# Expert attention with another look-ahead table, and the next pair's weights split two slots earlier

## The chip, the cores and the metric

The kernel runs on the 8 cores of one Trainium2 chip, with one program for all. A core has its own engines: TensorE (PE), VectorE (DVE), ScalarE (ACT), GpSimd (POOL) and SyncE (SP, which here only issues DMAs). The cores don't talk to each other: a batch belongs to two cores, and both compute all of its tokens up to the last feed-forward stage, where each takes its own half. The metric is the device time of the slowest core, in microseconds (us), as the median over runs.

## The reference, cut to what matters

Two layers of adaptive layer norm with attention and feed-forward parts, on 4 batches of 1024 tokens of width 128:

```python
x = x + ga * selective_scan(h)          # layer 0, 32 heads, sequential in the reference
x = x + gb * expert_attention(h)        # layer 0, 8 heads, 8 experts
x = x + ga * attention(h)               # layer 1, 16 heads
x = x + gb * attention_and_moe(h)       # layer 1
```

The part in question is the second line. Per head, a token's values come from the one expert that its gate picks, and so does its output matrix:

```python
gm = one_hot(argmax(gates)) * gates
values = einsum('bhne,ehdk,bnd->bhnk', gm, value_experts, x)
attn = softmax(causal(q @ k.T * SCALE))
out = einsum('bhne,ehkd,bhnk->bhnd', gm, output_experts, attn @ values)
```

The third line is the same attention without experts. The functions that the change touches serve both.

## The kernel before, in words

**Rounds and slots.** `att_pe`, `att_act`, `att_pool`, `att_dve` and `att_sp` write one instruction stream for each engine, first for the expert attention (`moe` true, 4 rounds), then for the plain attention (8 rounds). A round is a pair of heads. It has 16 slots u: slot u is key block j = u // 2 (128 keys) of head h = u % 2 of the pair. In slot u PE computes the scores of that block for all later queries (`scores`, L1500 and L1501, L1504 for the mask), ACT takes their exponential into `Pq` (`e{u}`, L1673), and PE, in odd slots, multiplies the block that is two behind with the values (`weighted`, L1528). POOL adds the exponentials of a block into `acc` (`a{u}`, L1764 for the first, L1768 for the others), from which PE forms the row sums of a round in slot 1 of the next (`tail`, L1540; then ACT L1653 and L1658, DVE L1854).

**Look-ahead.** The scores already hold the row maximum, so a round can start only when the maxima of its pair are known. They are computed a round ahead, between the slots' own work, as items that a table places: `SLOTS` gives for each slot three parts, separated by bars: before `scores`, after it, and after `weighted`. `OPENING` gives the order of the items of round 0, ahead of all slots. The items:
- `qk{h}`: PE projects queries and keys of head h (L644 to L646, two halves in two banks), ACT evicts them (L1635, L1636), DVE splits off the low parts (`ql`, L1819, L1822). `twice` and `dup` are copies on ACT (L1644, L1647).
- `x{h}{i}{f}`: PE multiplies query block i with a half f of the keys (L1480, L1483), DVE takes the row maxima (L1835). After a head's last one DVE joins two halves (`M`, L1800).
- `last{h}`: PE transposes the maxima (L1442), DVE writes them into `QB` (`R{h}`, L1803). Scores of head h in the next round wait for that.
- `V{c}{h}`: PE projects token block c through all 8 experts (L644 to L646), DVE multiplies with the gates into a product buffer (L1845), and for odd c POOL adds the eight up (L1727, L1729, L1731; in the opening for every c), for even c DVE (L1809). A minus sign means that the item is for this round and not for the next. There are two product buffers, one for odd and one for even c (the opening has two more), and a DVE product waits until the one before it in its buffer is summed.

Every item on PE that needs a PSUM bank takes banks 6 and 7 in turn, in slots 8 to 13 banks 2 and 4 too, and waits until DVE has read what was in it (`bank_free`). The engines run their streams in order, so an item that waits holds all behind it on its engine.

**The weights of the next pair.** SP loads the weights of round r when round r - 2 no longer needs its buffer (`att_sp`). TensorE works on them as a rounded part and a rest. `round_weights` on ACT writes the rounded part of `wqk` (L1598) and, for experts, of `wv` (L1600); `rest_of_weights` on POOL subtracts it (L1606, L1608). In round p, ACT does this for round p + 2 at the end of slot 12 and POOL at the end of slot 13. The `qk` items of round p + 2, in slot 0 of round p + 1, wait for POOL's part (`w_pool`, step `lo`), and so do the `V` items behind them. For rounds 0 and 1 it is done before the rounds, so the expert attention does it in rounds 0 and 1 only, the plain attention in rounds 0 to 5.

Of the kernel before, what the change touches and what calls it, by code (L numbers as in the profile page):

```python
# [107 lines left out]
def adaln_kernel(nc, A, out, parts_dram):  # L108
# [5 lines left out]
    with ctx:  # L114
# [10 lines left out]
        def bank(i, n=1):  # L125

            return PS[:, i:i + n, :].rearrange("p a b -> p (a b)")
# [1032 lines left out]
        def by_pool(item, h, r):  # L1160

            return item[0] == "V" and (item[1:2] in ("1", "3", "5", "7") or (len(item) > 1 and (item, h, r) in FIRST[True]))

        def steps_of_slot(text):

            def step(token):
# [7 lines left out]

        SLOTS = {
            True: (
                " | qk1 qk0 | twice0",
                " | V10 V00 x010 | V60- x000",
                " | x020 twice1 | V21-",
                " | V20- x040 | x041 x030",  # L1180
                " |  | V30- V40- dup0",
                " |  | ",
                "x060 V50 |  | x050 x061",
                " | x051 V61- x070 | V70",
                "x100 x110 x151 | x130 x071 V11 V01 x120 | ",
                "V31 |  | x140 V41",
                " | x170 | x150",
                " |  | x161",
                " | last0 V51 | ",
                "x171 dup1 | x141 | ",  # L1190
                "x160 |  | ",
                "V71 |  | last1",
            ),
            False: (
# [17 lines left out]
        }  # L1212
        OPENING = {
# [4 lines left out]
            ),  # L1218
            False: (
                "qk0 qk1 x040 twice0 twice1 x020 dup1 x010 x050 x030 x000 V0 dup0 x041 x141 x170 x140 x110 "  # L1220
# [6 lines left out]
        def steps_in(moe, p, u, part=None):  # L1227

            parts = PLAN[moe][u] if part is None else [PLAN[moe][u][part]]
            return [(what, h, p + ahead) for steps in parts for what, h, ahead in steps if p + ahead < ROUNDS[moe]]  # L1230
# [364 lines left out]
        def round_weights(act, S, r):  # L1595

            act.wait_ge(S.dma[r % 2], (r // 2 + 1) * 32)
            last = act.activation(wqk_hi[:, r % 2], wqk_both[:, r % 2], ACT.Copy)  # L1598
            if S.moe:
                last = act.activation(wv_hi[:, r % 2], wv_both[:, r % 2], ACT.Copy)  # L1600
            last.then_inc(*S.w_act.step("hi"))
# [21 lines left out]
        def att_act(act, moe):  # L1623

            S = mo if moe else at
# [23 lines left out]
            def tail(r, p):  # L1649

                act.wait_ge(*S.t_pe.upto("sum", r))
                act.wait_ge(*S.t_dve.before("n", r))
                act.activation(rs, bank(0, 2), ACT.Ln).then_inc(*S.t_act.step("ln"))  # L1653

            def reciprocal(r):

                act.wait_ge(*S.t_act.upto("ln", r))
                act.activation(rs, rs, ACT.Exp, scale=-1.0).then_inc(*S.t_act.step("r"))  # L1658

            def body(r, p, par, behind):  # L1660

                for u in range(2 * NT):
                    j, h = u // 2, u % 2
                    act.wait_ge(*S.s_pe.upto(f"s{u}", r))
                    if j >= 2:
                        act.wait_ge(*S.s_pe.upto(f"p{j - 2}", r))
                        act.wait_ge(*S.added(u - 4, r))
                    else:
                        act.wait_ge(*S.added(12 + u, r - 1))
                        if moe and r == 0:  # L1670
                            for step, _, _ in [step for step in FIRST[moe] if step[0][0] == "V" and step[1] == 1][-2:]:
                                act.wait_ge(*(S.v_pool.upto(f"a{step}1") if by_pool(step, 1, 0) else S.m_dve.upto(f"sum{step}1")))
                    act.activation(Pq[:, j % 2, h, P * j:T], bank(2 + 2 * h, 2)[:, P * j:T], ACT.Exp).then_inc(*S.s_act.step(f"e{u}"))  # L1673
                    if u == 1 and behind:
                        tail(*behind)
                    if u == 2 and behind:
                        reciprocal(behind[0])
                    maxima(steps_in(moe, p, u))
                    if u == 12 and p + 2 < S.n:
                        round_weights(act, S, p + 2)  # L1680
                act.wait_ge(*S.s_pe.upto(f"p{NT - 1}", r))
                act.activation(O[:, bass.ts(p, 1)].rearrange("k a t -> k (a t)"), bank(0, 2), ACT.Copy).then_inc(*S.s_act.step("o"))

            def end(r, p):

                tail(r, p)
                reciprocal(r)

            att_rounds(act, S, maxima, body, end, moe and (lambda: turn_act(act)))
            if moe:  # L1690
                for r in range(2):
                    round_weights(act, at, r)

        def att_pool(pool, moe):

            S = mo if moe else at
# [42 lines left out]
            def body(r, p, par, behind):  # L1739

                for u in range(2 * NT):
                    j, h = u // 2, u % 2
                    if moe:
                        if S.in_pool("a", u, r):
                            add(u, j, h, r)
                    else:
                        diagonal = Pq[:, j % 2, h, P * j:P * j + P]
                        pool.wait_ge(*S.s_act.upto(f"e{u}", r))
                        pool.affine_select(out=diagonal, in_=diagonal, compare_op=ALU.is_ge, fill=0.0, base=0, pattern=[[1, P]],  # L1749
                                           channel_multiplier=-1).then_inc(*S.s_pool.step(f"m{u}", r))  # L1750
                        if S.in_pool("a", u - 1, r):
                            add(u - 1, (u - 1) // 2, 1 - h, r)
                    maxima(steps_in(moe, p, u))
                    if u == 13 and p + 2 < S.n:
                        rest_of_weights(pool, S, p + 2)
                if not moe and S.in_pool("a", 2 * NT - 1, r):
                    add(2 * NT - 1, NT - 1, 1, r)

            def add(u, j, h, r):

                pool.wait_ge(*S.weighed(u, r))
                if j == 0:
                    pool.wait_ge(*S.t_pe.upto("sum", r - 1))
                    pool.tensor_tensor(acc[:, h], Pq[:, 0, h], one_col.to_broadcast([P, T]), ALU.mult  # L1764
                                       ).then_inc(*S.s_pool.step(f"a{u}", r))
                else:
                    pool.wait_ge(*S.s_pool.upto(f"a{u - 2}", r))
                    pool.tensor_tensor(acc[:, h, P * j:T], acc[:, h, P * j:T], Pq[:, j % 2, h, P * j:T], ALU.add  # L1768
                                       ).then_inc(*S.s_pool.step(f"a{u}", r))
# [887 lines left out]
```

## Time and profile before

| | us |
|---|---|
| median of 3 runs | 1360.17 (1356.47, 1360.17, 1360.48) |
| the profiled execution | 1356.99 |
| its span, on the slowest core (core 7) | 1355.5 |
| the other cores' spans | 1341.3 to 1351.6 |
| opening of the expert attention, about | 478 to 517 |
| its rounds 0, 1, 2, 3, from | 517, 567, 619, 671 |
| its output stage, about | 706 to 799 |
| the eight rounds of the plain attention, about | 837 to 1103 |

Times within the profile count from the start of core 7's span. A row of the timeline has start, length, engine, line, operation, output and inputs; a bracket at its end is the time that the engine idled before it, and the instruction that ended this. A row of the waits sums such idle time.

### The profile page before, as it was taken

The page shows a single profiled execution, that of the slowest core. Times are in us where ns is not written, and L with a number is a line of the kernel's source. Part 1 is how long each engine was busy: PE and PEld are TensorE (multiplying, and loading weights), DVE is VectorE, ACT ScalarE, POOL GpSimd, SP SyncE. Part 2 cuts the span into 40 slices and gives each one's busy share as a digit, 9 for nine tenths or more (in the row PEclk, how much of TensorE's full clock was granted, in tenths as well). Part 3 has the DMA queues.
Part 4 walks back from the last instruction along what each step waited for, and adds up shares of the span by engine and source line. Part 5 has one row for each costly group of instructions (what it writes and reads, how often), then busy time and mean ns, then how long its engine had stood idle before and what let it go on. Part 6 is the DMA issues. An engine that isn't in the chain of part 4 may idle for free.

```text
span 1355.5 us, 21020 instructions; the slowest of 8 cores (1341.3 to 1355.5 us)
## 1 busy us (share of the span) xinstructions
PE 1159.1 (86%) x5880; PEld 665.8 (49%) x5880; DVE 902.2 (67%) x1343; ACT 665.7 (49%) x889; POOL 634.9 (47%) x630
## 2 busy tenths in 40 slices
PE   5769999989998777898989977999999986798867
PEld 2546767666666454555533335555555542122123
DVE  4878888878786387787764446666767644677222
ACT  4446666565756433435330024666666433276723
POOL 7746565555554255776730001778787680000000
PEclk8779999999999878998989987999999798599969
DMA  5000000000000100010000000000000020000000
GB/s 172 14 1 3 3 3 3 3 3 4 2 4 2 40 1 1 21 51 2 1 1 16 28 15 7 7 7 7 7 7 1 1 76 0 0 1 1 1 1 8
DMA packets 8750, 17.82 MB, mean 13 GB/s; under 512 B 3200, under 2 KB 5120, under 8 KB 8096
## 3 DMA queue, kind: packets, MB, share of 16 engines
q1 hardware_dynamic: 8640, 16.47, 3.9%
q8 instruction: 55, 0.90, 0.3%
q14 instruction: 55, 0.45, 0.1%
HBM read 15.81 MB, written 0.66 MB: 12 GB/s over the span
## 4 chain that ended last, share of the span: by engine, by line
PE 57%; DVE 15%; ACT 14%; issue 11%; POOL 2%; DVEq 0%; DMA 0%; ACTq 0%; POOLq 0%
PE PS L1528 6%; PE PS L1583 5%; PE PS L1480 4%; PE PS L1500 4%; PE PS L1501 3%; PE PS L2077 2%; PE PS L644 2%; PE PS L2099 2%; PE PS L1540 2%; PE PS L723 2%; PE PS L2063 2%; PE PS L646 2%; PE PS L645 2%; DVE arena L2212 2%; DVE arena L1835 2%
## 5 line engine op out<-in xcount | busy, mean ns | idle before, releaser
L1673 ACT ACTIVATE arena<-PS 128x1024 f32<-128x1024 f32 (+3 forms) x192 | 124.2, 650 | 198.5 <-PE PS L1501 115.0
L1768 POOL TENSOR_TENSOR arena<-arena 128x896 f32<-128x896 f32 (+6 forms) x154 | 198.6, 1295 | 11.5 <-ACT arena L1673 11.0
L1835 DVE TENSOR_REDUCE arena<-PS 128x1 f32<-128x512 f32 (+3 forms) x288 | 146.9, 551 | 60.1 <-PE PS L1483 42.6
L1528 PE MATMUL PS<-arena 128*64 128x512 f32 (+3 forms) x576 | 115.5, 507 | 3.2 <-POOL arena L1749 2.5
L1500 PE MATMUL PS<-QA,KA 128*128 128x512 f32 (+3 forms) x288 | 113.9, 401 | 3.4 <-DVE QB L1803 3.3
L1749 POOL TENSOR_SCALAR_AFFINE_SELECT arena<-arena 128x128 f32<-128x128 f32 x128 | 47.3, 371 | 133.1 <-ACT arena L1673 133.0
L1480 PE MATMUL PS<-KA,QA 128*128 128x512 f32 (+3 forms) x288 | 100.1, 410 | 10.1 <-ACT QA L1644 5.3
L1501 PE MATMUL PS<-QB,KB 72*128 72x512 f32 (+3 forms) x288 | 102.9, 358 | 0.0
L2212 DVE TENSOR_REDUCE arena<-PS 128x1 f32<-128x512 f32 x128 | 82.5, 686 | 27.7 <-PE PS L2077 27.1
L2026 POOL TENSOR_TENSOR arena<-arena 128x512 f32<-128x512 f32 x4 | 5.1, 1270 | 169.4 <-ACT arena L2148 169.4
L1075 DVE TENSOR_TENSOR arena<-PS,arena 128x512 f32<-128x512 f32 x64 | 44.1, 689 | 55.2 <-PE PS L723 42.5
L1480 PEld LDWEIGHTS PS<-KA,QA 128*128 128x128 f32 x288 | 56.7, 205 | 46.0 <-issue 42.4
L1500 PEld LDWEIGHTS PS<-QA,KA 128*128 128x128 f32 x288 | 57.8, 201 | 41.8 <-issue 38.3
L2167 ACT ACTIVATE arena<-PS 128x1024 f32<-128x1024 f32 x64 | 64.5, 1025 | 26.8 <-PE PS L2088 26.7
L723 PE MATMUL PS<-arena 128*128 128x256 f32 x256 | 70.8, 399 | 7.2 <-ACT arena L908 4.3
L1893 DVE TENSOR_TENSOR arena<-arena,PS 128x1024 f32<-128x1024 f32 x36 | 43.6, 1221 | 45.2 <-PE PS L1572 37.3
L898 ACT ACTIVATE arena<-PS 128x512 f32<-128x512 f32 x64 | 38.2, 597 | 71.6 <-PE PS L711 58.0
L1583 PE MATMUL PS<-arena 128*128 128x512 f32 x128 | 64.9, 632 | 3.9 <-DVE arena L1893 3.9
L2077 PE MATMUL PS<-arena,scan_w 64*128 64x512 bf16 x128 | 47.8, 433 | 17.5 <-DVE arena L2212 17.3
L556 POOL TENSOR_TENSOR arena<-arena 128x1024 f32<-128x1024 f32 x16 | 38.0, 2373 | 52.7 <-DVE arena L1054 52.7
L1087 DVE SCALAR_TENSOR_TENSOR arena<-arena,PS 64x64 f32<-64x64 f32 x192 | 53.6, 279 | 11.9 <-DVE arena L1087 0.5
L1501 PEld LDWEIGHTS PS<-QB,KB 72*128 72x128 f32 x288 | 57.2, 198 | 4.5
(348 smaller groups left out, 2828.4 us busy)
## 6 DMA issues: line engine op xcount, KB each, us to landing
scan_w<-in_proj SPq DMA_DIRECT2D x3, 1024.0 KB, 14.1
arena<-in_moe_v SPq DMA_DIRECT2D x4, 512.0 KB, 4.4
arena<-in_moe_out SPq DMA_DIRECT2D x4, 512.0 KB, 4.2
scan_w<-in_ffn_experts SPq DMA_DIRECT2D x1, 2048.0 KB, 10.7
scan_w<-in_scan_out SPq DMA_DIRECT2D x1, 1024.0 KB, 18.5
arena<-in_att_qk SPq DMA_DIRECT2D x8, 128.0 KB, 2.1
arena<-in_mod SPq DMA_DIRECT2D x1, 768.0 KB, 8.0
xT<-in_x SPq DMA_DIRECT2D x1, 512.0 KB, 5.2
```

The lines of the kernel that those rows point to most:

```text
L723: last = mm(bank(5)[:, 2 * P * k:2 * P * k + 2 * P], Bro[par][:, P * c:P * c + P], Cblk[:, c].rearrange("n h t -> n (h t)"), start=True, s ...
L1480: last = mm(B[:, 0:k1 - k0], QA[:, par, h, P * i:P * i + P], KA[:, par, h, k0:k1], start=True, stop=not diag, skip_group_check=True)
L1500: mm(o, KA[:, par, h, P * j:P * j + P], QA[:, par, h, q0:q1], start=True, stop=False, skip_group_check=True)
L1501: last = mm(o, KB[0:KR, par, h, P * j:P * j + P], QB[0:KR, par, h, q0:q1], start=False, stop=not (diag and moe), skip_group_check=True)
L1528: last = mm(bank(i)[64 * h:64 * h + 64, q0 - HALF * i:q1 - HALF * i], V1[:, par, j, h, :], Pq[:, j % 2, h, q0:q1], start=(j == 0), stop=(j ...
L1583: last = mm(bank(i), wo_e[:, r % 2, e, :], v2(masked[:, e % 2, :])[i], start=(n == 2), stop=(n == NOUT), skip_group_check=True)
L1673: act.activation(Pq[:, j % 2, h, P * j:T], bank(2 + 2 * h, 2)[:, P * j:T], ACT.Exp).then_inc(*S.s_act.step(f"e{u}"))
L1768: pool.tensor_tensor(acc[:, h, P * j:T], acc[:, h, P * j:T], Pq[:, j % 2, h, P * j:T], ALU.add).then_inc(*S.s_pool.step(f"a{u}", r))
L1835: dve.tensor_reduce(dst, B[:, 0:n], AX.X, ALU.max).then_inc(*S.m_dve.step(name, r))
L2077: mm(bank(6 + h), Qs[g][a][row, P * i:P * i + P], v2(Ks[g][a])[f][row], start=True, stop=True, tile_position=(64 * h, 0)).then_inc(*fm_pe. ...
L2167: act.activation(P4[:, k % 2, 2 * a:2 * a + 2].rearrange("p a t -> p (a t)"), bank(2 + 2 * a, 2), ACT.Exp).then_inc(*fa_act.step(f"e{u}"))
L2212: dve.tensor_reduce(mhalf[:, 2 * a + h, f, i:i + 1], bank(6 + h), AX.X, ALU.max).then_inc(*fm_dve.step(f"x{a}{n}{h}"))
```

## The change

Three things are different. The table `SLOTS` for the expert attention has its items in other slots and parts, with the same items (so the same instructions) for a round. `OPENING` for the expert attention has its items in another order. And the weights are split in slots 10 (ACT) and 11 (POOL) of a round in place of 12 and 13, for both attentions.

```diff
         SLOTS = {
             True: (
-                " | qk1 qk0 | twice0",
-                " | V10 V00 x010 | V60- x000",
-                " | x020 twice1 | V21-",
-                " | V20- x040 | x041 x030",
-                " |  | V30- V40- dup0",
+                " | qk0 qk1 twice0 | ",
+                " | V10 V00 x000 | x010 V60-",
+                " |  | x020 V21- twice1",
+                " | V20- x030 | x040 V30-",
+                "dup0 |  | x041",
+                " | V40- | ",
+                "x060 V50 |  | ",
+                "x050 x061 | x051 V61- x070 | V70",
+                "x130 x151 x100 | x071 V11 | x110 V01 x120",
+                " | V31 | x161 V41",
                 " |  | ",
-                "x060 V50 |  | x050 x061",
-                " | x051 V61- x070 | V70",
-                "x100 x110 x151 | x130 x071 V11 V01 x120 | ",
-                "V31 |  | x140 V41",
-                " | x170 | x150",
-                " |  | x161",
-                " | last0 V51 | ",
-                "x171 dup1 | x141 | ",
-                "x160 |  | ",
+                "x140 x150 |  | x170",
+                " | last0 V51 x171 x160 | ",
+                " |  | dup1",
+                " |  | x141",
                 "V71 |  | last1",
             ),
...
         OPENING = {
             True: (
-                "g00 g10 g20 g30 g40 g50 g60 g70 V01 qk1 dup1 twice1 V11 turn0 x100 x110 x141 x150 qk0 "
-                "twice0 V10 dup0 x020 x000 x030 x041 V31 x010 x120 x140 x051 x171 x151 V50 x061 x050 V51 "
-                "x130 x070 x040 x060 x160 x161 V71 x071 x170 last0 last1 V70 V41 V00 "
+                "g00 g10 g20 g30 g40 g50 g60 g70 V01 qk1 dup1 twice1 turn0 x150 x141 x100 x110 V11 qk0 "
+                "twice0 V10 dup0 x020 x000 x030 x041 V31 x010 x120 x140 x051 x171 x151 x050 V50 V51 x061 "
+                "x060 x071 x070 x130 x040 x170 x160 x161 V71 last0 last1 V41 V70 V00 "
             ),
...
-                    if u == 12 and p + 2 < S.n:
+                    if u == 10 and p + 2 < S.n:
                         round_weights(act, S, p + 2)
...
-                    if u == 13 and p + 2 < S.n:
+                    if u == 11 and p + 2 < S.n:
                         rest_of_weights(pool, S, p + 2)
```

## Rows read from the trace of the kernel before

**Rows 1.** Page of the profile: the engines' busy time, share of the span, instructions.

```profile
PE 1159.1 (86%) x5880; PEld 665.8 (49%) x5880; DVE 902.2 (67%) x1343; ACT 665.7 (49%) x889; POOL 634.9 (47%) x630
```

**Rows 2.** Waits of PE, rounds 0 to 2: total us, times, longest.

```profile
PE PS L644 <- DVE QB L1822: 6.8, 5, 3.1
PE PS L644 <- POOL wv_lo L1608: 3.6, 2, 2.0
```

**Rows 3.** Timeline of PE where rounds 1 and 2 start.

```profile
568.69 0.47 PE L644 MATMUL PS<-h_hi,wqk_hi 128*128 128x512 f32 x1 [1.66 <-POOL wv_lo L1608]
...
569.45 0.39 PE L644 MATMUL PS<-h_hi,wqk_hi 128*128 128x512 f32 x1
...
620.85 0.47 PE L644 MATMUL PS<-h_hi,wqk_hi 128*128 128x512 f32 x1 [1.96 <-POOL wv_lo L1608]
```

**Rows 4.** Timeline of POOL, slots 10 to 13 of round 0.

```profile
558.88 2.66 POOL L1768 TENSOR_TENSOR arena<-arena 128x384 f32<-128x384 f32 x3
562.84 0.73 POOL L1727 TENSOR_TENSOR arena<-arena 128x256 f32<-128x256 f32 x1 [1.30 <-DVE arena L1845]
...
564.59 0.72 POOL L1768 TENSOR_TENSOR arena<-arena 128x256 f32<-128x256 f32 x1
565.27 0.73 POOL L1606 TENSOR_TENSOR wqk_lo<-arena,wqk_hi 128x256 fp32r<-128x256 f32 x1
565.96 2.37 POOL L1608 TENSOR_TENSOR wv_lo<-arena,wv_hi 128x1024 fp32r<-128x1024 f32 x1
```

**Rows 5.** Timeline of ACT, slots 10 to 12 of round 0 and the start of round 1.

```profile
557.20 0.49 ACT L1673 ACTIVATE arena<-PS 128x384 f32<-128x384 f32 x1 [2.18 <-POOL arena L1768]
...
560.54 1.05 ACT L1600 ACTIVATE wv_hi<-arena 128x1024 fp32r<-128x1024 f32 x1
...
569.71 0.59 ACT L1635 ACTIVATE KA<-PS 64x512 fp32r<-64x512 f32 x1 [1.51 <-PE PS L646]
```

**Rows 6.** Timeline of DVE, slots 12 to 15 of round 0: V51, V71, R1.

```profile
562.00 0.69 DVE L1845 TENSOR_TENSOR arena<-PS,arena 128x512 f32<-128x512 f32 x1
...
564.74 0.69 DVE L1845 TENSOR_TENSOR arena<-PS,arena 128x512 f32<-128x512 f32 x1 [0.39 <-POOL arena L1731]
565.46 1.22 DVE L1803 TENSOR_TENSOR QB<-PS,neg_delta 8x1024 fp32r<-8x1024 f32 x1
```

**Rows 7.** Timeline of PE, POOL and ACT at the end of the opening.

```profile
516.70 0.39 PE L1501 MATMUL PS<-QB,KB 72*128 72x512 f32 x1
...
514.61 0.73 POOL L1727 TENSOR_TENSOR arena<-arena 128x256 f32<-128x256 f32 x1 [3.06 <-DVE arena L1845]
...
516.36 0.72 POOL L1727 TENSOR_TENSOR arena<-arena 128x256 f32<-128x256 f32 x1
...
518.25 1.02 ACT L1673 ACTIVATE arena<-PS 128x1024 f32<-128x1024 f32 x1 [21.79 <-POOL arena L1731]
```

**Rows 8.** Timeline of DVE and PE, slots 6 and 7 of round 1.

```profile
595.62 0.69 DVE L1845 TENSOR_TENSOR arena<-PS,arena 128x512 f32<-128x512 f32 x1 [0.57 <-POOL arena L1731]
...
596.45 0.41 PE L1480 MATMUL PS<-KA,QA 128*128 128x384 f32 x1 [0.67 <-DVE arena L1845]
```

**Rows 9.** Timeline of POOL and PE, slots 13 to 15 of the plain attention's round 4.

```profile
1000.77 0.29 POOL L1749 TENSOR_SCALAR_AFFINE_SELECT arena<-arena 128x128 f32<-128x128 f32 x1
...
1002.42 0.65 PE L1528 MATMUL PS<-arena 128*64 128x256 f32 x4
```

**Rows 10.** SP's issue of round 2's weights (timeline); their size and landing (page).

```profile
547.24 0.42 SPq L1143 DMA_DIRECT2D arena<-in_moe_v  x1
...
arena<-in_moe_v SPq DMA_DIRECT2D x4, 512.0 KB, 4.4
```

**Rows 11.** Stretches A:B: length; busy PE, PEld, DVE, ACT, POOL (instructions); PEclk; DMA; GB/s.

```profile
573.90:577.50 3.60, 3.60 (x11) 2.53 (x10) 2.54 (x4) 3.02 (x5) 0.00 (x0) 0.53 0.00 0
...
621.60:628.80 7.20, 6.08 (x16) 3.69 (x15) 4.91 (x8) 4.95 (x9) 1.19 (x3) 0.53 0.00 1
...
670.80:674.70 3.90, 3.10 (x14) 1.11 (x14) 0.34 (x1) 2.05 (x2) 0.92 (x3) 1.00 0.00 0
```

## The prediction

> **What bounds the kernel now.** I read the page's table of engines first: PE is busy for 86% of the span, DVE for 67%, ACT and POOL for about half [rows 1]. So the question is where PE idles in the stretch that the change touches, 478 to 706 us, and the waits of PE answer it. In rounds 0 to 2 of the expert attention (517 to 671) PE waits 6.8 us in five pieces for DVE to empty the banks of the first `qk`, and 3.6 us in two pieces for POOL's rest of the weights, L1608 [rows 2]. The timeline of PE puts the latter at the starts of rounds 1 and 2: PE has finished the scores of slot 0 at 567.03 and 618.89 and idles 1.66 and 1.96 before the first product of `qk` [rows 3]. Between these ends PE is nearly gapless; one wait of 0.67 stands in slot 6 of round 1, and round 2 has one like it [rows 8].
>
> Why POOL is late is in its own timeline: after the adds of slots 10 to 12 it stands 1.30 for DVE's product V51, sums that, adds block 13, and only then, at 565.27, begins the subtraction, 0.73 + 2.37, which ends at 568.33 [rows 4]. ACT's half had long been done: its larger copy ended at 561.59 [rows 5].
>
> **Start of rounds 1 and 2: the split two slots earlier.** In slot 11 POOL comes to the split after a11. The three adds that start at 558.88 take 2.66, the last of them 0.72 (the 256-wide size at 564.59), so a11 ends at 560.8 [rows 4]. ACT does its half right after e10, which ends at 557.69: 1.05 and the small copy, some 1.5 in all, done by 559.2 [rows 5]. Hence the split lies at 560.8 to 563.9, and the weights are ready 3.1 before PE asks. Its cover is POOL's 1.30 idle and the time to the end of the round; if that cover were gone, the whole 3.1 would stand where 1.66 stands now.
>
> What is late next is behind it on POOL: a12 and the sum of V51. They come at 563.9 and 564.6; the three adds of a `V` take 1.75 (564.59 less 562.84, [rows 4]), so V51 is summed at 566.4 instead of 564.6. DVE's V71 needs that buffer and waits for it already today, 0.39 [rows 6]; it now runs 566.5 to 567.2, and R1 (1.22) behind it to 568.4. The first half of the first `qk` takes bank 6 from V71 and the second takes bank 7 from R1, so with 0.2 for the semaphore they start at 567.4 and 568.6, where they start at 568.69 and 569.45 now [rows 3]. Gain 1.3 and 0.85. ACT's first eviction follows 1.0 after the first half, and its third, which needs the second half, comes two evictions of 0.6 later [rows 5], so the first half decides: 1.3. Everything after, DVE's split of `qk` and the second `qk`, hangs on these evictions and moves with them. For round 2 the same chain gives 1.4, as the wait was longer. ACT's e11 starts about 0.9 later than now, but PE needs it first in slot 13, over 3 us on.
>
> Queues the moved work passes: on ACT e11 and e12, on POOL a12, V51 and a13, and nothing on SP. The weights' DMA is issued at 547.24, after V61 in slot 7, whose place hardly moves, and lands after 4.4 at 551.7 [rows 10]; ACT asks for it at 557.7 now. Margin 6, cost 0. If it landed later than that, ACT would hold e11 and with it PE.
>
> **Reordered items in the rounds.** Slot 6 of rounds 1 and 2: DVE's V50 waits 0.57 for POOL's sum of V30, and PE's x061, which needs the bank of V50, waits 0.67 [rows 8]. V30 moves from slot 4 to slot 3, so on POOL it stands ahead of a4, some 1.8 earlier; V50 then starts when DVE reaches it. Gain 0.5 in each of two rounds, bounds 0 and 0.8. Against that, V31 in slot 9 now takes its bank from V11, only three items earlier in DVE's order; I work out a PE wait of about 0.4 per round. It is covered as long as the starts of the next rounds hang on V71 and R1 (above), else it costs 1.2 in three rounds. I take 0.
>
> **The opening.** The exponential of slot 0 waits until POOL has summed the last two products of head 1, V71 and V41, whose buffers share its memory. It starts at 518.25, and PE's scores had ended at 517.09; V41's sum began at 516.36, after V70's at 514.61 [rows 7]. The new order puts V41 ahead of V70, so it has the place at 514.61 and is summed at 516.4. On PE, V41, V70 and V00 follow last1, which waits for M1; on DVE M1 now precedes V71 (0.69, the size in [rows 6]) rather than following it, so PE's scores end about 0.7 earlier, 516.4. The exponential then starts near 516.5. Gain 1.7; it is at least 1.0 if PE gains nothing (517.09 + 0.2), and 0 if V11, now behind the turn, delays the rest by as much. I take 1.7, since DVE is busy without a break there and its work is unchanged.
>
> **Plain attention.** ACT's copy (0.4) falls between e10 and e11, where it idles. POOL's 0.73 (L1606 in [rows 4]) moves ahead of the masks of slots 12 and 13. The later one ends at 1001.06 and PE needs it at 1002.42 [rows 9]; 0.73 fits into 1.36. Six rounds have this pattern, and their other margins are 1.5 to 1.9. Cost 0; with the cover gone, up to 6 x 0.73 = 4.4. Masks 14 and 15 stay where they are.
>
> **Sum.** 1.7 + 1.3 + 1.4 + 2 x 0.5 = 5.4. The profiled execution takes 1356.99 (span 1355.5), 3.2 below the median of the runs shown, two of which lie near 1360.3. From its own time: 1351.6; from the median 1360.17: 1354.8. No other cost is added: the instructions are the same in kind and number.
>
> **The clock.** The granted clock is not in the sum. After the starts of rounds 1 and 2 it is 0.53 for 3.6 and 7.2 us, that is the lower of the two levels (1.2 and 2.4 GHz), each time after PE had stood for much of the time before; where round 3 starts with few gaps it is 1.00 [rows 11]. PE is busy 9.7 in the two stretches, half of which, at most 4.8, would come back at the full level. In the other direction, a stretch as at round 2's start that befell round 1 as well would cost about 1.5.
>
> The Trainium skill, "TensorE: Matmul & The Clock Gate", Part 1, says that the gated clock is the default, that activity releases it and that idleness brings it back. By it the shorter gaps at the starts of rounds would keep the full clock more often; the trace agrees so far as round 3's start goes, and that rival's time is 1351.
>
> **The rivals.**
> 1. The chain moves on and takes the gain: POOL is 1 us later than worked out, so V71 and R1 come when the weights did. Break-even for the second half is a split that starts at 561.7 instead of 560.8. For it: POOL, DVE and PE all run without slack in slots 8 to 12, and the 1.30 was POOL's only idle there. Against: V11 and V31 come to DVE no later than now. Then the starts of rounds give 0, the opening and slot 6 some 2.7: 1357.5.
> 2. The clock comes back too: 5.4 plus some 4 of the 4.8: 1351.
> 3. Slower: V51's sum behind the split. If POOL reaches the split only at 565.3, as it does today, because DVE brings V31 late in slot 9 or ACT's half is held by the DMA, then V51, V71 and R1 end 4.5 later than worked out, and the second half of `qk` starts at 573.1 instead of 569.45. That is 3.6 lost at two starts; with 2.7 gained elsewhere it is 4.5 slower, 1364.7. It decides from a split start of some 563 us, 2.3 after mine.
> 4. The change doesn't do what it says: the weights still end the wait, 1360. Its part is in rival 1's chance.
>
> **How the numbers follow.** About 0.3% (4.1 us) is what a measurement of this kernel can tell from no change. Forecast 1354.8 (1352.5 to 1356.8): 0.47; rival 1 with 4: 0.28; rival 2: 0.15; rival 3: 0.10. Faster than 1356.1 are most of the forecast (0.40), rival 2, and a little of rival 1 (0.02): 0.57. Slower than 1364.3 is most of rival 3: 0.08. The rest, 0.35, is the same. The range leaves out half of rival 2 and most of rival 3: 1348.5 to 1361.5.
>
> **What would show it.** Right: no wait of PE for L1608 in the rounds; L1606 starts near 561 in round 0; V71 on DVE waits over 1.5 for POOL's L1731; the first exponential starts near 516.5; the span from there to the start of round 3's scores is shorter by 3 to 4; no new wait in the plain attention. Wrong: PE's first `qk` waits for R1 or V71 as long as it did for the weights; or PE waits for masks (L1749) six times more; or the stretches at 0.5 grow.

## The result, and the profile after

The changed kernel is slower: 1373.75 us (median of 4 runs, 1371.93 to 1377.24) against 1360.33 for the kernel before, a ratio of 1.0098 with a 95% interval of 1.0066 to 1.0130. The forecast was 1354.8, faster. In some executions the cores of one die, or of both, show a lower granted clock and the time is longer; the ratios and their intervals here and below leave these out, the medians hold all runs.

Most of the time went in one place. The table takes, on each core, the starts of the first exponentials of the rounds (L1673) and of the first maxima of each attention (L1835) as marks, and gives the mean over the 8 cores of the time between two marks, in the profiled execution of each kernel. "Reduced join" is the kernel of experiment e4.

| stretch | before | after | after, reduced join |
|---|---|---|---|
| up to the first maxima of the expert attention | 487.4 | 489.2 | 488.3 |
| its opening, to the first exponential | 27.5 | 26.0 | 25.5 |
| its rounds 0, 1, 2 | 49.5, 51.7, 51.2 | 49.0, 49.9, 48.4 | 49.8, 49.8, 48.4 |
| its round 3 and the output stage | 146.0 | 143.9 | 143.9 |
| opening of the plain attention | 18.8 | 19.0 | 19.1 |
| its rounds 0 and 1 | 68.2 | 67.9 | 67.2 |
| its rounds 2 to 5 | 135.9 | 156.1 | 134.7 |
| its rounds 6 and 7 | 57.1 | 56.9 | 55.1 |
| the rest | 255.0 | 258.5 | 257.7 |

The expert attention gained 8.6 us (325.8 to 317.2 from the second to the fourth line), more than the 5.4 that were forecast. The plain attention, forecast at no change, lost 19.8 (its three lines of rounds). The first and the last line, where the kernels are the same, are 1.8 and 3.5 longer; how much of that is chance can be seen from the kernel of e4, which was profiled twice (e10) and has 257.7 and 256.2 in the last line.

**The expert attention.** Waits of PE from round 0 to the start of round 3, on the slowest core (core 2), which answer [rows 2]:

```profile
PE PS L644 <- DVE QB L1822: 6.8, 8, 2.2
PE PS L1480 <- DVE arena L1845: 1.2, 2, 0.7
```

These are the two largest of six sums. The 1.2 are waits in slot 1 of rounds 0 and 1; the waits of slot 6 [rows 8] are gone, and so is L1608. The starts of rounds 1 and 2 in PE's timeline answer [rows 3]; the exponentials of slot 0 start at 568.84 and 619.10 here:

```profile
569.00 0.47 PE L644 MATMUL PS<-h_hi,wqk_hi 128*128 128x512 f32 x1 [0.31 <-DVE arena L1845]
...
570.24 0.47 PE L644 MATMUL PS<-h_hi,wqk_hi 128*128 128x512 f32 x1 [0.30 <-DVE QB L1803]
...
619.03 0.47 PE L644 MATMUL PS<-h_hi,wqk_hi 128*128 128x512 f32 x1 [0.36 <-DVE arena L1845]
```

And the chain behind it, in the timelines of POOL and of DVE (for [rows 4] and [rows 6]) and of ACT at the end of the opening (for [rows 7]):

```profile
562.55 0.74 POOL L1606 TENSOR_TENSOR wqk_lo<-arena,wqk_hi 128x256 fp32r<-128x256 f32 x1
563.24 2.38 POOL L1608 TENSOR_TENSOR wv_lo<-arena,wv_hi 128x1024 fp32r<-128x1024 f32 x1
```

```profile
568.16 0.69 DVE L1845 TENSOR_TENSOR arena<-PS,arena 128x512 f32<-128x512 f32 x1 [1.83 <-POOL arena L1731]
568.88 1.22 DVE L1803 TENSOR_TENSOR QB<-PS,neg_delta 8x1024 fp32r<-8x1024 f32 x1
```

```profile
520.45 1.03 ACT L1673 ACTIVATE arena<-PS 128x1024 f32<-128x1024 f32 x1 [20.32 <-PE PS L1501]
```

The split lies 3.2 ahead of the exponential, V71 waits 1.83 for POOL's sum of V51, and on this core the bracket of the first exponential now names PE's scores instead of POOL's sums (so it does on 4 of the 8 cores; on the others it is still POOL's L1731).

**The plain attention.** Waits of PE there, first of the kernel before (core 7), then of the changed one (core 2):

```profile
PE PS L1442 <- DVE arena L1800: 5.9, 9, 2.4
PE PS L1528 <- POOL arena L1749: 1.8, 5, 0.5
```

```profile
PE PS L1442 <- DVE arena L1800: 15.5, 7, 3.1
PE PS L1528 <- POOL arena L1749: 1.4, 4, 0.5
```

The wait for masks (L1749), the only one that the forecast weighed, did not grow. The wait of the transposition (`last0`, L1442) for DVE's join of the two halves of the maxima (`M0`, L1800) did. The join handles 128x4 numbers. DVE's timeline in round 2 of the changed kernel, then POOL's in the same stretch, then PE's:

```profile
923.89 4.18 DVE L1800 TENSOR_TENSOR arena<-arena 128x4 f32<-128x4 f32 x1
927.99 1.01 DVE L1835 TENSOR_REDUCE arena<-PS 128x1 f32<-128x256 f32 x2
```

```profile
922.72 1.26 POOL L1768 TENSOR_TENSOR arena<-arena 128x512 f32<-128x512 f32 x1
923.95 0.29 POOL L1749 TENSOR_SCALAR_AFFINE_SELECT arena<-arena 128x128 f32<-128x128 f32 x1
924.21 1.00 POOL L1768 TENSOR_TENSOR arena<-arena 128x384 f32<-128x384 f32 x1
925.18 0.72 POOL L1606 TENSOR_TENSOR wqk_lo<-arena,wqk_hi 128x256 fp32r<-128x256 f32 x1
...
927.33 0.71 POOL L1768 TENSOR_TENSOR arena<-arena 128x256 f32<-128x256 f32 x1
```

```profile
928.22 0.27 PE L1442 MATMUL PS<-ident,arena 128*8 128x128 f32 x1 [3.00 <-DVE arena L1800]
```

The join needs no semaphore here; its wait stands inside its own length, 4.18. It ends at 928.07, when POOL's run of instructions without a pause ends (927.33 + 0.71 = 928.04). The same join in round 3 of the kernel before, DVE's row first, POOL's after it:

```profile
964.06 1.36 DVE L1800 TENSOR_TENSOR arena<-arena 128x4 f32<-128x4 f32 x1
```

```profile
964.38 1.02 POOL L1768 TENSOR_TENSOR arena<-arena 128x384 f32<-128x384 f32 x1
965.34 0.30 POOL L1749 TENSOR_SCALAR_AFFINE_SELECT arena<-arena 128x128 f32<-128x128 f32 x1
965.61 1.00 POOL L1768 TENSOR_TENSOR arena<-arena 128x384 f32<-128x384 f32 x1
```

It got through at 965.42, where POOL went from an add to a mask. In the changed kernel the split stands right behind that add.

What PE does then is in the stretches of core 2 (columns as in [rows 11]); the first is the end of round 2, with the wait of 3.00 in it:

```profile
919.00:929.00 10.00, 7.00 (x42) 3.78 (x42) 9.39 (x11) 2.66 (x7) 9.05 (x14) 1.00 0.01 2
929.00:939.20 10.20, 10.20 (x32) 6.11 (x33) 4.98 (x9) 4.72 (x7) 2.42 (x6) 0.50 0.07 19
939.20:960.00 20.80, 20.80 (x107) 12.35 (x106) 13.40 (x21) 16.14 (x23) 16.26 (x16) 1.00 0.01 2
```

Behind the wait the granted clock is 0.50, the lower of the two levels, for 10.2 us. Whole rounds of the same core, rounds 1 to 4 with it:

```profile
863.70:897.60 33.90, 33.02 (x176) 19.59 (x175) 23.32 (x37) 23.03 (x35) 27.05 (x33) 1.00 0.03 7
897.60:936.80 39.20, 36.12 (x175) 21.11 (x174) 27.08 (x37) 22.95 (x35) 27.11 (x33) 0.90 0.03 8
936.80:976.80 40.00, 36.98 (x175) 22.09 (x174) 27.16 (x37) 23.08 (x34) 27.14 (x33) 0.88 0.02 6
976.80:1018.20 41.40, 38.34 (x175) 22.76 (x174) 27.20 (x37) 23.23 (x35) 27.14 (x33) 0.83 0.02 6
```

A round grows from 33.9 to some 40: 3.0 of it is the wait, the other half is put down to the clock, which e9 below tests.

In rounds 0 to 6 on 8 cores there are 56 joins of head 0 in a profiled execution (round 7 looks ahead to nothing). Of the kernel before 28 took up to 0.5 us, 25 took 1.3 to 1.7, and 3 took 3.5 to 4.3; of the changed one 20, 7 and 29.

### The profile page after: what moved, and what is told of

It is laid out like the page before. It is cut to its first block, busy times and chain, and to the rows that moved or that the text cites. A ratio compares the mean times of both kernels' runs of the same rounds, so it can differ in the third digit from the quotient of the medians.

```text
span 1375.7 us, 20981 instructions; the slowest of 8 cores (1351.0 to 1375.7 us)
## 1 busy us (share of the span) xinstructions
PE 1184.1 (86%) x5841; PEld 685.2 (50%) x5880; DVE 914.0 (66%) x1343; ACT 665.3 (48%) x889; POOL 637.1 (46%) x630
## 4 chain that ended last, share of the span: by engine, by line
PE 63%; DVE 14%; ACT 11%; issue 9%; POOL 1%; DVEq 0%; ACTq 0%; POOLq 0%
PE PS L1528 7%; PE PS L1583 5%; PE PS L1480 4%; PE PS L1500 4%; PE PS L1501 4%; PE PS L644 3%; PE PS L723 3%; PE PS L2077 2%; PE PS L646 2%; PE PS L645 2%; PE PS L2099 2%; PE PS L1540 2%; PE PS L760 2%; DVE arena L2212 2%; PE PS L2063 2%
## 5 line engine op out<-in xcount | busy, mean ns | idle before, releaser
L1673 ACT ACTIVATE arena<-PS 128x1024 f32<-128x1024 f32 (+3 forms) x192 | 124.0, 649 | 216.4 <-PE PS L1501 156.3
L1835 DVE TENSOR_REDUCE arena<-PS 128x1 f32<-128x512 f32 (+3 forms) x288 | 147.2, 551 | 67.1 <-PE PS L1483 47.1
L1528 PE MATMUL PS<-arena 128*64 128x512 f32 (+3 forms) x576 | 119.5, 523 | 3.2 <-POOL arena L1749 2.5
L1749 POOL TENSOR_SCALAR_AFFINE_SELECT arena<-arena 128x128 f32<-128x128 f32 x128 | 47.3, 372 | 155.4 <-ACT arena L1673 155.4
L723 PE MATMUL PS<-arena 128*128 128x256 f32 x256 | 73.8, 413 | 4.8 <-ACT arena L908 2.5
L2077 PE MATMUL PS<-arena,scan_w 64*128 64x512 bf16 x128 | 47.4, 428 | 17.8 <-DVE arena L2212 17.5
## 6 DMA issues: line engine op xcount, KB each, us to landing
scan_w<-in_scan_out SPq DMA_DIRECT2D x1, 1024.0 KB, 17.8
```

The source lines that it names most:

```text
L723: last = mm(bank(5)[:, 2 * P * k:2 * P * k + 2 * P], Bro[par][:, P * c:P * c + P], Cblk[:, c].rearrange("n h t -> n (h t)"), start=True, s ...
L1528: last = mm(bank(i)[64 * h:64 * h + 64, q0 - HALF * i:q1 - HALF * i], V1[:, par, j, h, :], Pq[:, j % 2, h, q0:q1], start=(j == 0), stop=(j ...
L1835: dve.tensor_reduce(dst, B[:, 0:n], AX.X, ALU.max).then_inc(*S.m_dve.step(name, r))
L2077: mm(bank(6 + h), Qs[g][a][row, P * i:P * i + P], v2(Ks[g][a])[f][row], start=True, stop=True, tile_position=(64 * h, 0)).then_inc(*fm_pe. ...
```

## The experiments

Theory A: the join waits for POOL, and the split in slot 11 closes the gap through which it used to slip. The table gives for each run the ratio to the kernel before (with its interval), the joins of head 0 by length in the profiled execution, and the mean over the cores of the plain attention's rounds, from the first exponential of round 0 to the last of round 7.

| run | ratio to before | joins up to 0.5 / 1.3 to 1.7 / 3.5 and more | plain rounds |
|---|---|---|---|
| before | | 28 / 25 / 3 | 261.1 |
| after | 1.0098 (1.0066 to 1.0130) | 20 / 7 / 29 | 280.9 |
| e1, plain split back | 0.9982 (0.9952 to 1.0013) | 25 / 21 / 10 | 266.0 |
| e2, plain split alone | 1.0169 (1.0129 to 1.0209) | 21 / 8 / 27 | 278.9 |
| e3, POOL's part back | 1.0004 (0.9977 to 1.0031) | 23 / 28 / 5 | 262.6 |
| e4, after with the reduced join | 0.9925 (0.9905 to 0.9945) | 56 / 0 / 0 | 257.0 |
| e5, before with the reduced join | 0.9945 (0.9910 to 0.9980) | 56 / 0 / 0 | 257.0 |
| e6, e5 and the expert split | 0.9900 (0.9863 to 0.9937) | 56 / 0 / 0 | 257.1 |
| e7, e5 and the tables | 0.9901 (0.9865 to 0.9937) | 56 / 0 / 0 | 256.9 |
| e8, split between mask and add | 0.9965 (0.9938 to 0.9992) | 20 / 29 / 7 | 264.3 |
| e9, products ahead of `last0` | one run, 1370.36 us | 18 / 7 / 31 | 276.4 |
| e10, e4 again | 0.9866 (0.9835 to 0.9896) | 56 / 0 / 0 | 256.9 |
| e11, e4 with POOL's part in slot 15 | 0.9885 (0.9850 to 0.9919) | 56 / 0 / 0 | 256.7 |

### e1 and e2: the plain split undone, and done alone

e1 takes the changed kernel and puts the plain split back; e2 takes the kernel before and moves that split alone.

```diff
-                    if u == 10 and p + 2 < S.n:
+                    if u == (10 if moe else 12) and p + 2 < S.n:
...
-                    if u == 11 and p + 2 < S.n:
+                    if u == (11 if moe else 13) and p + 2 < S.n:
```

```diff
-                    if u == 12 and p + 2 < S.n:
+                    if u == (12 if moe else 10) and p + 2 < S.n:
...
-                    if u == 13 and p + 2 < S.n:
+                    if u == (13 if moe else 11) and p + 2 < S.n:
```

> The changed kernel, with the plain attention's split back in slots 12 and 13; the expert attention keeps 10 and 11 and its new tables. Theory A (POOL's split in slot 11 of the plain attention closes the gap through which DVE's join of the maxima, L1800, slips between POOL's instructions; PE stands 3 us behind it and the clock falls): joins of head 0 of 3.5 us and more become rare again (3 of 56 rounds before, 28 of 56 after), the plain attention falls by 19.8 us in the mean of the cores, and the expert attention's gain of 8.6 us stays, so about 1351.5. Rival B (the faster expert attention or its new tables bring the clock down later, whatever the plain attention does): low stretches stay in the plain rounds 2 to 6, and the time stays near 1373.

> The kernel before, with only the plain attention's split moved to slots 10 and 11; old tables, the expert attention's split in 12 and 13. Theory A: the plain rounds lose as in the changed kernel, some 20 us in the mean, so about 1380, with joins of 4.2 us in about half of the rounds, each with about 3 us of PE waiting and a low stretch behind it. Rival B: nothing happens, 1360.

e2 settles the place: with nothing else changed, 27 of 56 joins are long and the plain rounds lose 17.8 us. Its time rose as expected: the ratio is 1.0169, and about 1380 us, some 1.015 of the kernel before, was forecast. PE's waits on its slowest core, and one of its rounds there:

```profile
PE PS L1442 <- DVE arena L1800: 13.7, 8, 3.0
```

```profile
901.70:941.40 39.70, 36.62 (x175) 21.51 (x174) 27.06 (x37) 23.01 (x35) 27.07 (x33) 0.88 0.03 8
```

Rival B, that the faster expert attention brings the clock down later, falls with that. e1 undid the loss only in part (the plain rounds fell by 14.9 of the 19.8), and its time missed its expectation: about 1351.5 was expected, 1356.57 came, which can't be told from before. Ten joins were long, nine of them in rounds 1 to 3 of cores 0, 2 and 6, against three in the kernel before. The expert attention's gain is there (317.1 in the mean of the cores); the time is that of the slowest core, and in the profiled execution that is core 2, one that was hit.

### e3: ACT's copy in slot 10, POOL's part in slot 13

```diff
-                    if u == 11 and p + 2 < S.n:
+                    if u == (11 if moe else 13) and p + 2 < S.n:
```

> The changed kernel, with POOL's part of the plain attention's split back in slot 13, while ACT's copy stays in slot 10. Theory A (it is POOL's instruction): like the run with both parts put back, about 1351.5, joins mostly 0.2 to 1.6 us. Rival C (ACT's copy between the exponentials e10 and e11 delays the scores and what hangs on them): the time stays near 1373.

The plain rounds return to 262.6 with ACT's copy still early, so rival C falls: it is POOL's instruction. The median, 1357.58, missed the expected 1351.5. A like reason as in e1 is near, but not shown: 5 joins were long, two of them on the slowest core of the profiled execution, which itself took 1351.09.

### e4 and e5: the join with one input

The two halves of the maxima are written side by side, and the join is a reduction over one input; e4 does this to the changed kernel, e5 to the kernel before.

```diff
-        mcol, mhigh = cv.take(2, NT), cv.take(2, NT // 2)
+        mboth = cv.take(2, 2 * NT); mcol = mboth[:, :, 0:NT]
...
-                        dve.tensor_tensor(mcol[:, h, 4:NT], mcol[:, h, 4:NT], mhigh[:, h], ALU.max).then_inc(*S.m_dve.step(f"M{h}", r))
+                        dve.tensor_reduce(mcol[:, h, 4:NT], mboth[:, h, NT:2 * NT].rearrange("p (f i) -> p i f", f=2), AX.X, ALU.max).then_inc(*S.m_dve.step(f"M{h}", r))
...
-                    dst = mhigh[:, h, i - 4:i - 3] if f else mcol[:, h, i:i + 1]
+                    dst = mboth[:, h, NT + 4 * f + i - 4:NT + 4 * f + i - 3] if i >= 4 else mcol[:, h, i:i + 1]
```

> The changed kernel, split in 10 and 11 everywhere, but DVE's join of the two halves of the maxima is a reduction with one input in place of a maximum of two inputs; the halves lie side by side for it. Theory A in its narrow form (a DVE instruction with two inputs from on-chip memory is what stands behind POOL's instructions, one with one input is not): every join takes under 0.5 us, PE waits for it under 0.2, no low stretches in the plain rounds, about 1350. Rival D (DVE stands behind POOL whatever the form, or the wait has another cause): joins of 4.2 us remain in half of the rounds and the time stays near 1373.

> The kernel before, its join of the maxima done by the reduction with one input. Theory A: the three long joins of its 56 rounds go, and those of 1.3 to 1.6 us with them; the mean of the cores falls by 2.7 us and the slowest core is no longer one that was hit, about 1351. Rival D (the form of the join matters only beside an early split): no change, 1359. Either way this run is the base for the next two, free of long joins.

DVE's row of a join in e4, and POOL's run beside it, as unbroken as before and with the split in slot 11:

```profile
921.42 0.16 DVE L1800 TENSOR_REDUCE arena<-arena 128x4 f32<-128x8 f32 x1
```

```profile
920.21 1.26 POOL L1768 TENSOR_TENSOR arena<-arena 128x512 f32<-128x512 f32 x1
921.43 0.29 POOL L1749 TENSOR_SCALAR_AFFINE_SELECT arena<-arena 128x128 f32<-128x128 f32 x1
921.69 1.00 POOL L1768 TENSOR_TENSOR arena<-arena 128x384 f32<-128x384 f32 x1
922.66 0.72 POOL L1606 TENSOR_TENSOR wqk_lo<-arena,wqk_hi 128x256 fp32r<-128x256 f32 x1
```

All 56 joins take 0.16 to 0.17 us, no plain round from 1 on has a low stretch, and the plain rounds fall to 257.0, 23.9 below the changed kernel and 4.1 below the one before. Rival D falls. e4 changes the operation, the number of inputs from SBUF (the memory that holds the `arena` buffers) and the place of the halves at once. That it is the inputs can be seen in the trace of the kernel before (core 7; instructions, then shortest, median and longest in ns):

```profile
L1845 DVE TENSOR_TENSOR arena<-PS,arena x64: 671/691/693, 483.8 to 691.5; 128x512 f32<-128x512 f32 x64
L1854 DVE TENSOR_TENSOR arena<-arena x12: 1225/2648/2762, 589.6 to 1109.2; 128x1024 f32<-128x1024 f32 x12
```

L1845 is the same kind of instruction as the join, but has one of its inputs in PSUM: on 8 cores it takes 0.67 to 0.69 in all 399 cases in which it overlaps an instruction of POOL. L1854 has both in SBUF, and up to the last exponential it takes 1.22 to 1.23 in the 8 cases without an overlap and 1.30 to 2.76 in the 80 with one.

e4 took 1345.2 us, and again 1343.17 as e10: faster than both kernels. e5 shows that the trap stood in the kernel before too: its plain rounds fell by 4.1 us (2.7 expected), its time by the ratio 0.9945 (1355.7, where 1351 was expected).

### e6 and e7: the expert split and the tables, each on the base of e5

e6 adds the split in slots 10 and 11 of the expert attention to e5, e7 the new `SLOTS` and `OPENING` with both splits in 12 and 13; e4 is both and the plain split.

```diff
-                    if u == 12 and p + 2 < S.n:
+                    if u == (10 if moe else 12) and p + 2 < S.n:
...
-                    if u == 13 and p + 2 < S.n:
+                    if u == (11 if moe else 13) and p + 2 < S.n:
```

> The kernel before with the one-input join, and the expert attention's split in slots 10 and 11; old tables, the plain attention's split in 12 and 13. Theory F (the forecast's sum): the first product of qk comes 1.3 to 1.4 us earlier in rounds 1 and 2, POOL's L1608 ends no wait of PE there, 2.7 us below the base. Theory G (the low stretches at the starts of the rounds go with the shorter waits): 5 us or more below the base. Rival H (the wait moves to V71 and R1 in full): no difference from the base.

> The kernel before with the one-input join and the new tables; both splits stay in slots 12 and 13. Theory F: the first exponential comes 1.7 us earlier after the opening and slot 6 gains 0.5 in two rounds, 2.7 us below the base, while PE still waits 1.7 to 2.0 us for L1608 at the starts of rounds 1 and 2. Rival I (the tables carry the whole gain of the expert attention, 8.6 us, and the split none): 8 us below the base.

From the opening's first maxima to the plain attention's first (mean of the cores) e5 takes 323.9, e6 319.9, e7 321.1, e4 317.4. So the split is worth 4.0 and the tables 2.8, and together they give 6.5. The split lies between theory F's 2.7 and theory G's 5. (By the ratios e6 and e7 are each some 6 us below e5, but the runs of e5 alone lie between 1347.56 and 1363.24.) In e6 the first product of `qk` starts 1.3 us earlier than in e5 in both rounds, as theory F has it, and yet these rounds are 2.3 and 2.2 us shorter. For the rest, about 1 us each, theory G's mechanism fits: rounds 1 and 2 of e5 (core 5) and then of e6 (core 1):

```profile
570.80:622.70 51.90, 46.45 (x222) 27.85 (x222) 41.10 (x61) 23.30 (x33) 37.21 (x43) 0.97 0.10 34
622.70:673.80 51.10, 47.41 (x222) 28.13 (x222) 41.08 (x61) 22.16 (x31) 36.56 (x45) 0.93 0.00 1
```

```profile
564.90:614.20 49.30, 45.41 (x223) 26.69 (x223) 41.22 (x63) 23.26 (x33) 37.30 (x44) 1.00 0.10 36
614.20:663.00 48.80, 45.23 (x222) 26.38 (x222) 41.95 (x62) 22.19 (x32) 35.41 (x44) 1.00 0.01 1
```

For the same products PE is busy 1.0 and 2.2 us less, at a granted clock of 1.00 in place of 0.97 and 0.93; all 8 cores of e6 have 1.00 in both rounds. Core 3 of e5 has 1.00 in round 1 too and takes 50.7 there, against 51.2 to 52.1 on its other cores and 49.3 in e6; so at the same clock 1.4 of the gain is left. In e7 the opening is 1.6 shorter and the stretch behind round 3's last exponential 0.9, but rounds 1 and 2 gain 0.1 at most, although PE's waits of slot 6, 0.7 and 0.8 on every core of e5, are gone. PE still waits for L1608, about 1.9 on every core against 1.6 to 1.8 in e5, and its granted clock in the two rounds is 0.93 and 0.93 in place of 0.97 and 0.95 in the mean of the cores, at which it is busy 2.0 us more in both together.

```profile
570.47 0.58 PE L644 MATMUL PS<-h_hi,wqk_hi 128*128 128x512 f32 x1 [1.86 <-POOL wv_lo L1608]
```

### e8: the split between a mask and an add

```diff
                                            channel_multiplier=-1).then_inc(*S.s_pool.step(f"m{u}", r))
+                        if u == 12 and p + 2 < S.n:
+                            rest_of_weights(pool, S, p + 2)
...
-                    if u == 11 and p + 2 < S.n:
+                    if moe and u == 11 and p + 2 < S.n:
```

> The changed kernel with the two-input join, POOL's split of the plain attention in slot 12 between its mask and its add, so that an add is followed by a mask as before; ACT's copy in slot 10. Theory A1 (the join slips in where POOL goes from an add to a mask, and the split in slot 11 stands right behind the add in question): joins of 1.3 to 1.6 us where the changed kernel has 4.2, long ones as rare as before or in e3, about 1357. Theory A2 (0.73 us more of POOL's work ahead of its first idle moment is enough, in whatever order): joins of about 4.2 us in half of the rounds, about 1373.

Two lines are new, so the join is L1802 here and the add L1770. Round 3 on the slowest core (core 6), DVE first:

```profile
953.32 1.35 DVE L1802 TENSOR_TENSOR arena<-arena 128x4 f32<-128x4 f32 x1
```

```profile
953.62 1.02 POOL L1770 TENSOR_TENSOR arena<-arena 128x384 f32<-128x384 f32 x1
954.58 0.31 POOL L1749 TENSOR_SCALAR_AFFINE_SELECT arena<-arena 128x128 f32<-128x128 f32 x1
954.85 0.74 POOL L1606 TENSOR_TENSOR wqk_lo<-arena,wqk_hi 128x256 fp32r<-128x256 f32 x1
```

POOL does the same 0.74 ahead of its first pause, one instruction later than in the changed kernel, and the join gets through at the step from the add to the mask. Long joins fall from 29 to 7, and the time came out at 1358.44 (expected about 1357). Joins that came at the same moment can be set side by side: 23 of the changed kernel came 0.07 to 0.14 us ahead of the end of an add that the split follows, and all took 4.16 to 4.22; 29 of e8 came 0.08 to 0.13 ahead of the end of an add that a mask follows, and all took 1.3 to 1.6. So it is the order of POOL's instructions (theory A1), not the amount of work (A2).

### e9: products in place of the wait

```diff
+                        if not moe and h == 0:
+                            for _ in range(8):
+                                mm(bank_of(moe, what, h, r), QA[:, r % 2, 0, 0:P], KA[:, r % 2, 0, 0:HALF], start=True, stop=True,
+                                   skip_group_check=True)
                         pe.wait_ge(*S.m_dve.upto(f"M{h}", r))
```

> The changed kernel with the two-input join, and eight more products of 128x512 on PE ahead of the transposition of head 0's maxima in each round of the plain attention, into the bank that the transposition overwrites; they need some 2.9 us, about what PE waits behind a join of 4.2 us. Theory J (it is PE's standing still that lets the clock fall, and this costs the rest of the 6 us of such a round): joins of 4.2 us remain, PE waits under 0.5 us for them, the clock stays at 1.00 in the plain rounds, and every round takes 33.8 + 2.9 = 36.7 us, also those with a long join. Rival K (the clock falls for another reason, or the 6 us are the late items behind the join): rounds with a long join still take 39 us or more, with low stretches.

The eight products took 2.01 us, not 2.9, so a wait of 1.2 stayed (lines are 4 higher here):

```profile
962.31 2.01 PE L1443 MATMUL PS<-KA,QA 128*128 128x512 f32 x8
965.52 0.27 PE L1446 MATMUL PS<-ident,arena 128*8 128x128 f32 x1 [1.19 <-DVE arena L1804]
```

That round on core 0, with a join of 4.23:

```profile
934.90:971.80 36.90, 34.89 (x184) 20.90 (x183) 27.08 (x37) 22.95 (x35) 27.12 (x33) 1.00 0.03 7
```

Of 31 long joins 25 were not followed by a low stretch, and those rounds took 36.9 to 37.6 us, about 3 less than the long-join rounds without the eight products, though PE did more. After 6 the clock still fell (38.6 to 38.9), five of them in round 1. In the six kernels with the two-input join and no added products (before, after, e1, e2, e3, e8) the clock fell after all 81 long joins and after none of the other 255. So the low stretch belongs to PE's standing still, theory J, with a residue that J's full form (under 0.5 of waiting, the clock always at 1.00) did not foresee; the products took 0.9 us less than it had counted on.

### e10 and e11: does the place still matter?

```diff
-                    if u == 10 and p + 2 < S.n:
+                    if u == (10 if moe else 12) and p + 2 < S.n:
...
-                    if u == 11 and p + 2 < S.n:
+                    if u == (11 if moe else 15) and p + 2 < S.n:
```

> The changed kernel with the one-input join once more, beside the next run: 1345 by every theory.

> The one-input join and the new tables, the expert attention's split in slots 10 and 11, and the plain attention's with ACT in slot 12 and POOL at the end of slot 15, where POOL idles. Theory A: with the one-input join the place of the plain split doesn't matter, within 1 us of the run beside it. Rival L (POOL's earlier split also holds the masks back and PE behind them, as the forecast's price of up to 4.4 us had it): 2 to 4 us faster than the run beside it.

The plain rounds agree within 0.2 us (256.9 and 256.7), so rival L falls: with the one-input join an early split of the plain attention costs nothing, masks included. The medians, 1343.17 and 1347.08, are further apart than the 1 us that theory A allowed, and in the direction against rival L; the ratios' intervals overlap, and the mean of the cores differs ahead of both attentions (487.8 against 490.4), where the kernels are the same.

## Why the prediction was wrong

The sign was wrong. By its own steps:

- **The opening: right.** Forecast 1.7; 1.5 in the mean of the cores from before to after, 1.6 from e5 to e7. The exponential now waits for PE, as worked out, on 4 of the 8 cores; on the others POOL's sum is still the last, which the forecast had at the same moment.
- **Starts of rounds 1 and 2: the chain was right to 0.1 us.** Against round 1's first exponential the forecast has the split at -6.4 to -3.3, V71 at -0.7, R1's end at +1.2 and the first product at +0.2; core 2 shows -6.3 to -3.2, -0.7, +1.3 and +0.2. What is late next was named: V71 behind POOL's sum. The price was too small: 2.7 for both rounds, where e6 gains 4.5 in them, 1.3 each by the earlier product and about 0.9 each where the clock is higher.
- **Slot 6: the wait went, the gain did not come.** 1.0 was forecast for two rounds; e7 gains 0.1 in them. The waits are gone, but 0.4 came back in the two waits for L1608, and PE ran at a lower granted clock. On top of the split the tables give nothing in these rounds either: together they take 98.1 in e6 and 98.2 in e4.
- **Not in the forecast:** 2.1 us from the start of round 3 to the end of the output stage, and 0.5 in round 0. The tables have 1.1 of the 2.1 (e5 to e7); what makes it was not followed up.
- **V31's bank and the DMA: right at 0.** PE's waits of 0.31 to 0.36 for L1845 are those of `qk` for V71.
- **Plain attention: this step failed.** It priced the moved split at 0 and, uncovered, at 4.4, by the margin of the masks to PE [rows 9]. That margin held: the wait for L1749 is 1.4 in four pieces after, 1.8 in five before. The step asked who waits for POOL by semaphores and left out who waits for POOL without one. DVE's join does, and what it costs is 6.0 us in a round: 3.0 of PE's waiting and 3.0 of the clock behind it, where a join that slips through at the next step costs 0.4 (rounds 1 to 5 of the six kernels: 33.8 with a join up to 0.5, 34.2 with 1.3 to 1.7, 39.8 with a long one). With 26 more long joins and 18 fewer of the middle length on 8 cores, this makes 18.6 of the 19.8 us.
- **The clock: left at 0, and wrong on both sides.** It gave something back at the starts of rounds (rival 2's mechanism) and took more in the plain attention.

The danger stood in the trace of before, though not the number of joins that the new place would hit. PE's waits in the plain attention put L1442 behind L1800 first, 5.9 us in 9 pieces, ahead of the masks' 1.8 on which the step rests; and L1800, 128x4 numbers, takes there between 0.16 and 3.55 us. Its length, which varies twentyfold for one shape, held a wait that no semaphore shows. What followed the longest, core 7, round 6, was a wait of PE of 2.37 in a round of 39.0 (first the lengths of L1800 in ns, shortest, median and longest):

```profile
L1800 DVE TENSOR_TENSOR arena<-arena x14: 161/238/3553, 862.8 to 1075.0; 128x4 f32<-128x4 f32 x14
```

```profile
1069.65 0.37 PE L1442 MATMUL PS<-ident,arena 128*8 128x128 f32 x1 [2.37 <-DVE arena L1800]
```

```profile
1039.70:1078.70 39.00, 36.56 (x175) 21.48 (x174) 26.51 (x37) 22.70 (x33) 26.39 (x32) 0.87 0.01 1
```

The Trainium skill, "SBUF — State Buffer", Who interferes with whom, has the rule that speaks against the change: a DVE instruction with both inputs in SBUF contends with a GpSimd instruction that reads it, and a `tensor_reduce` on this chip does not. The runs agree on both halves: up to 4.28 us (e9) for the join with two inputs, 0.16 to 0.17 in all 56 of a kernel for the one with one. The Trainium skill has the loser blocked for the other's whole instruction; the trace shows the join standing for seven of POOL's instructions in a row, and there the measurement decides.

On the clock, the Trainium skill, "TensorE: Matmul & The Clock Gate", Part 1, has idleness bring the lower clock back; 81 falls after 81 long joins agree.

Two things stay open. The first is which steps between POOL's instructions let the join through: it got through from an add to a mask where it came up to about 0.14 us ahead of the end of the add before that, and not where it came earlier (kernel before, e8); at the step from the add to the split it got through in no round. The second is what sets those tenths of a microsecond, and so why e1 had 10 long joins where the kernel before had 3 in the one execution that was profiled.

## What to carry to other kernels

Before moving work to another slot of an engine, list who waits for that engine without a semaphore: look in the trace for small instructions whose length varies by more than their shape explains, and take the chain from there. Where such an instruction is on the way to TensorE, give it a form that doesn't contend (here one input in place of two, 0.16 us instead of up to 4.28) before the work is moved; the same change of slots then gained instead of losing. And price a wait of TensorE with the clock behind it: here 3.0 us of waiting cost 6.0 us of a round.

## What was not expected of the hardware

- A DVE instruction on 128x4 numbers with two inputs from SBUF took 0.16 to 4.28 us, by where POOL was in its run; with one input it took 0.16 to 0.17.
- The step is sharp: with the add before ending 0.05 us after the join came, the join took 0.3; with 0.10, it took 1.35 before the change and 4.2 after.
- Waiting of 2.4 to 3.1 us by PE was followed by the lower clock 81 times in 81; 2.0 us of products and 1.2 of waiting in the same place, 6 times in 31.
